# Softmax scores from 128-row matmuls, with Q kept twice and zero on the other head's rows

### What does this kernel compute?

```python
# x: (8, 2048, 1024) float32; every part reads layernorm(x) and is added to x
x = x + attn_a(layernorm(x))            # cumulative sums with rotors
x = x + layernorm(x) @ sign(weight).T   # ffn
x = x + attn_b(layernorm(x))            # causal softmax attention
x = x + layernorm(x) @ sign(weight).T   # ffn again, same weights

# attn_b: H = 16 heads of D = 64
Q = x @ Wq.T + bq;  K = x @ Wk.T + bk;  V = x @ Wv.T + bv
wei = einsum('bhqd,bhkd->bhqk', Q, K) / sqrt(64)
att = softmax(where(causal, wei, -inf))
out = einsum('bhqk,bhkd->bhqd', att, V) @ Wo.T + bo
```

### What does the change do?

Q of a pair is written twice. QT keeps the first head's rows and is zero on rows 64 to 127; QU, in the place of sign weights WS[3], keeps the second head's rows and is zero on rows 0 to 63. The zeros come from the eviction's per-partition scale (0.125 or 0) and bias. Both score matmuls read all 128 rows of KT. The reload of WS[3] waits for the last scores.

```diff
         if g >= 2:
             t.wait_ge(s_exp, g - 1)
-            qt, kk = QT2[p % 2], KT2[p % 2]
-            t.matmul(ps[:, 0:n], kk[0:64, kt * 128:kt * 128 + 128],
-                     qt[0:64, qoff:qoff + n], start=True, stop=not diag,
-                     tile_position=(0, 0))
-            ins = t.matmul(ps[:, 512:512 + n],
-                           kk[64:128, kt * 128:kt * 128 + 128],
-                           qt[64:128, qoff:qoff + n], start=True,
-                           stop=not diag, tile_position=(64, 0))
+            kk = KT2[p % 2][:, kt * 128:kt * 128 + 128]
+            t.matmul(ps[:, 0:n], kk, QT2[p % 2][:, qoff:qoff + n],
+                     start=True, stop=not diag)
+            ins = t.matmul(ps[:, 512:512 + n], kk,
+                           QU2[p % 2][:, qoff:qoff + n], start=True,
+                           stop=not diag)
...
             if kind == "q":
+                if no == 0:
+                    v.wait_ge(t_pj, 64)
+                    v.wait_ge(d_so, 32)
                 v.tensor_scalar(QT2[p % 2][:, j * 512:j * 512 + 512], bank,
-                                0.125, DER[:, p:p + 1], ALU.mult,
+                                VECS[:, 24:25], DER[:, p:p + 1], ALU.mult,
+                                ALU.add)
+                v.tensor_scalar(QU2[p % 2][:, j * 512:j * 512 + 512], bank,
+                                VECS[:, 25:26], DER[:, 8 + p:9 + p], ALU.mult,
                                 ALU.add).then_inc(v_qkv, 1)
...
+            s.wait_ge(t_s, 40 * NB)
             s.dma_start(out=WS[3], in_=wsgn_d[:, 4096:8192]).then_inc(d_ws, 16)
...
+         0.125 * (np.arange(128)[:, None] // 64 == np.arange(2)).astype(f32)],
```

More of the change, by code:

```diff
@@ L84, in build_program @@
     wobT_d = ext("wobT", [D, D])
-    vecs_d = ext("vecs", [128, 24])
+    vecs_d = ext("vecs", [128, 26])
     gate_d = ext("gate", [128, 32])
@@ L103, in build_program @@
         IMO = e(nc.sbuf_tensor("IMO", [128, 384], BF16))
-        VECS = e(nc.sbuf_tensor("VECS", [128, 24], F32))
+        VECS = e(nc.sbuf_tensor("VECS", [128, 26], F32))
         GATE = e(nc.sbuf_tensor("GATE", [128, 32], F32))
@@ L107, in build_program @@
         ISQC = e(nc.sbuf_tensor("ISQC", [128, 16], F32))
-        DER = e(nc.sbuf_tensor("DER", [128, 10], F32))
+        DER = e(nc.sbuf_tensor("DER", [128, 18], F32))
         IDENT, MASK, ONES = (IMO[:, 0:128], IMO[:, 128:256], IMO[:, 256:384])
-        HPI, EPSC = DER[:, 8:9], DER[:, 9:10]
+        HPI, EPSC = DER[:, 16:17], DER[:, 17:18]
         WS = [W[:, i * 4096:(i + 1) * 4096] for i in range(4)]
@@ L138, in build_program @@
         QT2 = (reg(0, 2048), reg(4096, 2048))
+        QU2 = (WS[3][:, 0:2048], WS[3][:, 2048:4096])
         KT2 = (reg(2048, 2048), reg(6144, 2048))
@@ L877, in vector_program @@
             v.wait_ge(d_con, 80)
-            v.tensor_single_scalar(DER[:, 0:8], VECS[:, 0:8], 0.125,
-                                   ALU.mult).then_inc(v_con, 1)
-            v.wait_ge(v_con, 3)
+            v.tensor_scalar(DER[:, 0:8], VECS[:, 0:8], VECS[:, 24:25], 1.0,
+                            ALU.mult, ALU.mult).then_inc(v_con, 1)
+            v.tensor_scalar(DER[:, 8:16], VECS[:, 0:8], VECS[:, 25:26], 1.0,
+                            ALU.mult, ALU.mult).then_inc(v_con, 1)
+            v.wait_ge(v_con, 4)
             vector_holo(v)
@@ L1150, in _prep_inputs @@
         [col(arr("L0_attn_b_bq")), col(arr("L0_attn_b_bk")),
-         col(arr("L0_attn_b_bo"))], axis=1))
+         col(arr("L0_attn_b_bo")),
+         0.125 * (np.arange(128)[:, None] // 64 == np.arange(2)).astype(f32)],
+        axis=1))
     shared["gate"] = wide(np.concatenate(
```

### What does the profiler show before the change?

One profiled execution on the slowest core, in us unless ns is written; L12 is line 12 of the kernel. 1 busy time (PEld: TensorE's weight loads), 2 busy tenths in 40 slices (PEclk: granted clock), 3 DMA queues, 4 the chain that ended last, 5 costly groups with the idle time before them and its releaser, 6 DMA issues.

```text
span 1204.2 us, 15801 instructions; the slowest of 8 cores (1193.0 to 1204.2 us)
## 1 busy us (share of the span) xinstructions
PE 964.0 (80%) x4736; PEld 401.6 (33%) x4736; DVE 556.8 (46%) x837; ACT 694.8 (58%) x1002; POOL 29.4 (2%) x36
## 2 busy tenths in 40 slices
PE   1577656787758887666799999999999998996588
PEld 0123222332323333222343533434343432332233
DVE  5567776687865443333532423232323322323553
ACT  6656565586657443333365666777676876564600
POOL 0000000000000001000000000000000000000000
PEclk9878878898878888888899999999999998998899
DMA  9320005400033006000011111101030201000033
GB/s 205 109 79 14 14 9 84 79 23 15 18 55 108 1 1 70 0 1 1 1 19 23 19 23 19 19 1 19 2 53 1 36 1 70 1 1 1 18 114 149
DMA packets 45231, 44.27 MB, mean 37 GB/s; under 512 B 20224, under 2 KB 33248, under 8 KB 44640
## 3 DMA queue, kind: packets, MB, share of 16 engines
q0 software_dynamic: 28128, 16.78, 10.7%
q1 hardware_dynamic: 13904, 20.20, 5.1%
q10 hardware_dynamic: 3120, 6.29, 1.7%
HBM read 45.36 MB, written 10.49 MB: 46 GB/s over the span
## 4 chain that ended last, share of the span: by engine, by line
PE 58%; ACT 15%; DVE 12%; issue 10%; DMA 4%; DVEq 0%; ACTq 0%; SPq 0%
PE PJ L481 15%; PE PS L542 7%; PE PT L573 7%; PE PJ L526 6%; PE PT L575 5%; PE PJ L517 4%; DMA REG<-REG 3%; PE PT L363 3%; ACT REG L1061 3%; PE PJ L376 3%; PE PT L353 2%; PE PJ L389 2%; ACT LNT L1036 2%; ACT REG L902 2%; DVE REG L721 2%
## 5 line engine op out<-in xcount | busy, mean ns | idle before, releaser
L1061 ACT ACTIVATE REG<-PS 128x1024 bf16<-128x1024 f32 (+1 forms) x320 | 272.5, 894 | 154.6 <-PE PS L551 86.0
L481 PE MATMUL PJ<-LNT,W 128*128 128x512 bf16 x512 | 124.9, 406 | 38.8 <-DVE XT L777 38.8
L573 PE MATMUL PT<-REG 128*128 128x512 bf16 (+1 forms) x320 | 114.0, 356 | 21.1 <-ACT REG L1070 21.1
L481 PE MATMUL PJ<-BIG,W 128*128 128x512 bf16 x512 | 123.0, 396 | 9.6 <-DVE XT L777 9.5
L526 PE MATMUL PJ<-LNT,W 128*128 128x512 bf16 x512 | 122.4, 383 | 7.7 <-DVE XT L777 7.7
L396 PE MATMUL PS<-REG 128*128 128x512 bf16 x128 | 57.3, 448 | 77.7 <-DVE PS L747 32.9
L777 DVE TENSOR_TENSOR XT<-XT,PJ 128x512 f32<-128x512 f32 x96 | 64.8, 685 | 114.8 <-PE PJ L481 114.8
L542 PE MATMUL PS<-REG 64*128 64x512 bf16 (+1 forms) x320 | 113.9, 356 | 1.8 <-ACT REG L1061 0.5
L545 PE MATMUL PS<-REG 64*128 64x512 bf16 (+1 forms) x320 | 114.6, 358 | 0.0
L575 PE MATMUL PT<-REG 128*128 128x512 bf16 (+1 forms) x320 | 112.2, 351 | 0.0
L1036 ACT ACTIVATE LNT<-XT 128x512 bf16<-128x512 f32 x96 | 59.2, 617 | 85.1 <-PE PJ L481 75.1
(11 more groups left out here) (103 smaller groups left out, 1242.5 us busy)
## 6 DMA issues: line engine op xcount, KB each, us to landing
yT<-XT SPq DMA_DIRECT2D x32, 256.0 KB, 2.2
XT<-xT ACTq DMA_DIRECT2D x3, 2048.0 KB, 11.0
REG<-REG SPq DMA_DIRECT2D x32, 112.0 KB, 2.1
XT<-xT SPq DMA_DIRECT2D x2, 1024.0 KB, 9.4
W<-wk POOLq DMA_DIRECT2D x2, 1024.0 KB, 11.5
W<-wv POOLq DMA_DIRECT2D x2, 1024.0 KB, 17.6
W<-woa POOLq DMA_DIRECT2D x2, 1024.0 KB, 13.1
W<-wts POOLq DMA_DIRECT2D x2, 1024.0 KB, 12.4
```

Source lines behind the costliest of these rows:

```text
L481: ins = t.matmul(PJ2[u % 2], ws[k // 4][:, k % 4 * D + mb * 128: k % 4 * D + mb * 128 + 128], sub(src, k, c), start=(k == 0), stop=(k == N ...
L573: t.matmul(PTA[:, o:o + n], vb[:, v0:v0 + 128], ep[:, 0:n], start=(kt == 0), stop=(kt == last))
L1061: s.activation(two(ep)[:, :, 0:n], two(ps[:])[:, :, 0:n], AF.Exp).then_inc(s_exp, 1)
```

### What were the times without the change?

| What | Value |
|---|---|
| profiled execution, its own time | 1205.79 us |
| span of its slowest core (core 3) | 1204.2 us |
| spans of the eight cores | 1193.0 to 1204.2 us |
| TensorE matmuls, whole span | 964.0 us busy, 80% |
| ScalarE / VectorE, whole span | 694.8 us, 58% / 556.8 us, 46% |
| exponentials (L1061) | 320, 272.5 us busy |
| score matmuls L542 and L545 | 320 each, 113.9 and 114.6 us busy |
| value matmuls L573 and L575 | 320 each, 114.0 and 112.2 us busy |
| Q evictions on VectorE (L819), 640 to 1085 us | 751 ns each |
| last score matmul starts; first matmul of the last projection | 1082.65 us; 1131.84 us |

### What did the forecast say?

The prediction took TensorE to set the pace where the change acts. Wide pairs +2 us, narrow pairs -9 and the first extra eviction +1 summed to -6 us: 1199 us, between 1192 and 1207.

### Faster or slower?

Run time went up by 0.66%.

The changed kernel takes 1213.10 us (median of 11 runs), against 1205.19 us before (10 runs): a ratio of 1.0066, with a 95% interval from 1.0055 to 1.0078. It is slower by about 8 us, where 6 us faster was forecast. The profiled execution took 1213.06 us, the span of its slowest core (core 4) was 1211.5 us. Executions in which the cores of one die ran at a lower granted clock than those of the other are left out of the ratios and, from here on, of the medians, which makes 1212.9 us of the changed kernel's time and 1205.3 us of the time before, measured again beside the first experiments.

What follows compares the result with a forecast made beforehand.

Steps and rivals of the forecast that it cites:

- TensorE's spacing: Softmax-stage score steps: a 512-column pair costs TensorE 0.42 us with lead-in, two 128-row matmuls 0.43.
- the way to 1231 us: Score steps: the 0.10 us lead-in stays for 320 steps, adding 32 us; slower by over 2% had chance 0.06.
- the narrow steps: Score steps, 32 each of 128, 256, 384 columns: -0.15, -0.10, -0.04 us per step, together -9 us.
- that TensorE sets the pace of every step: Between 900 and 1000 us: TensorE sets the pace, busy 95 of 100 us, ScalarE 76, VectorE 29.
- the prediction's 0.01 us a step: Score steps of 512 columns: 0.43 us instead of 0.42, over 224 pairs some 2 us more.
- the second eviction, put at 1 us: VectorE: 32 more operations of about 0.75 us have room; only the first, ahead of the first scores, costs +1 us.
- The late reload of half the sign weights: Between last scores and the projection needing these weights: about 49 us available, so it costs nothing.

### Why was the prediction wrong?

**The main cause.** Two costs that the prediction put at nothing and at 1 us make the kernel 8 us slower. With 128-row matmuls the second head's scores are ready 0.20 us later, and the exponential of both heads waits for them. And Q's second eviction is one that TensorE has to wait for at the start of the stage. The first costs about 3 us: with one copy of Q only, the 128-row kernel took 1208.7 us against 1205.3 before, and with both copies it took 1212.9 against 1210.1 with 64-row pairs. The second costs 4 to 5 us: with pairs and both copies the kernel took 1210.1 us against 1205.3, and with 128-row matmuls the second copy made 1212.9 out of 1208.7. Each of these differences of whole times is sure only to about three microseconds either way. Inside the time, 2.3 us are found in the long stretch of the softmax stage (from its fifth step to the start of the last pair of heads, 398.9 us before and 401.2 after), about 2.6 at its start, and about 2 in the clock behind the long stretch; the rest was not located.

**TensorE's spacing was read rightly.** The prediction took a wide pair at 0.42 us with its lead-in and two 128-row matmuls at 0.43. After the change the first score matmul starts 0.22 us behind the value matmul, and the two take 0.43 us. So the way to 1231 us that it named, a lead-in that stays with the scores, did not come. It took the narrow steps, of 384, 256 and 128 columns, at 0.04, 0.10 and 0.15 us less. Where TensorE waits for nothing they fell by 0.05, 0.10 and 0.16. With 128-row matmuls in the narrow steps only, the kernel took 1202.1 us, faster than before, and the long stretch of the stage was 5.9 us shorter than with pairs throughout.

**The step that failed: that TensorE sets the pace of every step.** It was read from the mean of 100 us, 95 us busy against 76 on ScalarE. But a wide step (512 columns) without a projection unit is 0.86 us of work for TensorE, and full exponentials start 0.92 us apart, so in a run of such steps TensorE waits for ScalarE. There the start of the exponential counts. A pair, whose matmuls run side by side, lets it start 0.55 us after the first score matmul; two matmuls in a row let it start after 0.75. With two score buffers, the way from the scores through the exponential (1.02 us) to the next scores in the same buffer (0.14 us) then takes 1.91 us for two steps, and the exponentials start 0.96 us apart. The wide steps that wait grow by 0.1 to 0.2 us, the others by 0.00 to 0.02. Over the 195 wide steps of the long stretch this is +7.6 us where the prediction's 0.01 us a step gives 2, and it eats the narrow steps' gain, 5.3 us there. The test that settles it makes only the exponentials shorter (256 columns a head): then the 128-row form shortens the same stretch by 4.5 us, from 377.6 to 373.1, where with full exponentials it lengthens it by 2.4.

**The mis-sized term: the second eviction, put at 1 us.** That VectorE has the room is right for the stage's long stretch: with pairs and two evictions the long stretch took 398.8 us, as before. But at the start of the stage the evictions hand back the PJ buffers, into which the projections go, and TensorE waits for them twice. The timeline of TensorE before, core 3, at the first value projections (in brackets the idle time ahead of an instruction, and what ended it):

```profile
581.62 3.65 PE L517 MATMUL PJ<-W,LNT 128*128 128x256 bf16 x32 [2.19 <-DVE REG L819]
...
597.54 3.13 PE L517 MATMUL PJ<-W,LNT 128*128 128x256 bf16 x16 [3.47 <-DVE REG L819]
...
601.55 1.91 PE L517 MATMUL PJ<-W,LNT 128*128 128x256 bf16 x16
```

The same after the change, core 3; L826 is the second eviction:

```profile
580.82 3.65 PE L520 MATMUL PJ<-W,LNT 128*128 128x256 bf16 x32 [2.97 <-DVE W L826]
...
597.52 3.57 PE L520 MATMUL PJ<-W,LNT 128*128 128x256 bf16 x16 [4.40 <-DVE W L826]
...
601.95 2.56 PE L520 MATMUL PJ<-W,LNT 128*128 128x256 bf16 x16
```

The waits grow by 0.8 and 0.9 us. The first stands ahead of the first scores, where the prediction expected its 1 us; the second, between the third and the fourth step, it left out. Behind the second the projections themselves are slower. The granted clock says why, before and then after, core 3, in windows of 6 us (the last three columns are granted clock, DMA share and GB/s):

```profile
594.00:600.00 6.00, 2.53 (x15) 1.87 (x15) 3.84 (x5) 0.34 (x1) 1.80 (x1) 0.84 0.00 0
600.00:606.00 6.00, 6.00 (x41) 3.34 (x39) 2.65 (x6) 2.41 (x4) 0.00 (x0) 0.88 0.00 0
```

```profile
594.00:600.00 6.00, 2.48 (x12) 1.75 (x13) 3.82 (x5) 0.00 (x0) 1.80 (x1) 0.70 0.00 0
600.00:606.00 6.00, 6.00 (x39) 4.11 (x37) 1.63 (x5) 1.28 (x2) 0.00 (x0) 0.73 0.00 0
```

On seven of the eight cores the engine spends longer at 1.2 GHz after 4.4 us of idle than it did after 3.5 before the change. The first four steps take 16.6 us instead of 14.7; where the clock was back sooner, on one core in most kernels with two copies, they took 15.2 to 15.4. So 1.2 to 1.4 us of the 1.9 go with the clock, and the rest with the wait. With the 0.7 to 0.8 us ahead of the first scores that is some 2.6 us at the start of the stage.

**What the prediction left out: the clock behind the long stretch.** It took the last pair of heads and the layer norm behind the stage as unchanged. TensorE idles 2.31 us ahead of that layer norm in both kernels, and then sums for it. Before, core 3:

```profile
1087.78 1.89 PE L353 MATMUL PT<-LNT,IMO 128*128 128x512 bf16 x8 [2.31 <-DVE REG L836]
1089.51 1.89 PE L363 MATMUL PT<-REG,IMO 128*128 128x512 bf16 x8
```

Before, core 1:

```profile
1075.64 3.42 PE L353 MATMUL PT<-LNT,IMO 128*128 128x512 bf16 x8 [2.31 <-DVE REG L836]
1078.86 2.08 PE L363 MATMUL PT<-REG,IMO 128*128 128x512 bf16 x8
```

After, core 4:

```profile
1092.51 2.72 PE L356 MATMUL PT<-LNT,IMO 128*128 128x512 bf16 x8 [2.31 <-DVE REG L843]
1095.03 2.79 PE L366 MATMUL PT<-REG,IMO 128*128 128x512 bf16 x8
```

After the change the same sixteen matmuls are partly at the lower clock level: from the first start to the last end they take 5.3 us, against 3.6 on core 3 before. But before, four cores took 5.3 us too, core 1 among them, and these four had the shorter last pair, 78.8 us against 80.3. So the last pair and what follows have to be taken together. From the start of the last pair to the end of the program all eight cores took 201.9 to 202.5 us before. After the change seven took 203.7 to 204.4 and one 202.4. With pairs and both copies five took 202.7 to 202.9, one 201.4, and two at a still lower clock 213.6 to 213.7; with 128-row matmuls and one copy six took 199.6 to 200.0 and two 202.9 to 203.1. So about 2 us of the loss lie here, in the clock. They go neither with the second copy alone nor with the 128-row form alone. How a change at the start or inside of the stage comes to move the clock behind it was not tried, and with one profile for each kernel chance can't be ruled out.

**What held.** The late reload of half the sign weights does no harm: it is issued at 1087.90 us on core 4, the two loads of these weights take 4.9 us to land (median), and the projection that needs them begins at 1138.90, some 50 us later.

### What carries over to other kernels?

Where two engines hand buffers to each other, a high mean busy share doesn't make one of them the pace of every step: compare the two engines' work in each kind of step. Where the one waits for the other, add up the round trip through the buffers too, and not only the two busy times. In such steps what counts is when the last piece of the consumer's input is ready, so two matmuls side by side are worth more there than the same slots in a row. Choose the form by step: here 128-row matmuls in the narrow steps and pairs in the wide ones (1202.1 us) were faster than 128-row matmuls throughout (1212.9) and than pairs throughout (1205.3 with one copy of Q, 1210.1 with two). And look at the first buffers of a stage by themselves, since an eviction that has room on average can be waited for there.

### What was not expected of the hardware?

- A 64-row pair of 512 columns between 128-row matmuls costs 0.10 us of lead-in (it starts 0.31 us after the matmul before it, not 0.21), and the matmul behind it starts 0.32 us after it: 0.42 us together, as much as its two matmuls cost as 128-row ones in a row (0.43). But its results are ready 0.20 us earlier (exponentials start 0.55 against 0.75 us after the first score matmul).
- Full exponentials on ScalarE overlap: each takes 1.02 us from start to end, and five in a row took 4.69.
- One microsecond more of idle (4.40 against 3.47 us) went with a longer stretch at 1.2 GHz behind it on seven of eight cores: sixteen 256-column matmuls took 3.57 and then 2.56 us instead of 3.13 and 1.91.
